# Routed experts of a Flamingo layer: 22 units of 256 tokens recast as 16 of 256 and 6 of 128

**Trace summary.** One profiled execution on the slowest core, in us unless ns is written; L12 is line 12 of the kernel. 1 busy time (PEld: TensorE's weight loads), 2 busy tenths in 40 slices (PEclk: granted clock), 3 DMA queues, 4 the chain that ended last, 5 costly groups with the idle time before them and its releaser, 6 DMA issues.

```text
span 1325.3 us, 21806 instructions
## 1 busy us (share of the span) xinstructions
PE 1260.5 (95%) x7755; PEld 1114.2 (84%) x7755; DVE 919.0 (69%) x1718; ACT 699.6 (53%) x1137; POOL 192.5 (15%) x188
## 2 busy tenths in 40 slices
PE   3889999999999999999999999999999999999992
PEld 3668878887887888788778799999999999999992
DVE  6638765766876566677577774547777777877864
ACT  4547653335664443566543233246666677776750
POOL 3200002520000261000026200450000000000035
PEclk8889999999999999999999999999999999999996
DMA  9100000000000100000220000156666676667654
GB/s 309 50 1 1 0 1 32 1 1 1 1 1 0 33 1 0 1 0 1 69 91 32 0 10 1 61 190 192 210 205 215 208 221 219 209 205 213 207 162 148
DMA packets 60197, 116.12 MB, mean 88 GB/s; under 512 B 5997, under 2 KB 37598, under 8 KB 60126
## 3 DMA queue, kind: packets, MB, share of 16 engines
q1 hardware_dynamic: 55918, 106.80, 25.5%
q0 software_dynamic: 3072, 8.39, 2.0%
q10 hardware_dynamic: 1136, 0.02, 0.0%
HBM read 97.08 MB, written 18.11 MB: 87 GB/s over the span
## 4 chain that ended last, share of the span: by engine, by line
PE 79%; DVE 5%; POOL 4%; ACT 3%; issue 3%; DMA 1%; DVEq 0%; POOLq 0%; SPq 0%; ACTq 0%
PE quad L102 25%; PE quad L103 25%; PE quad L104 25%; POOL expert_in L1759 2%; DVE ring_lo L865 1%; POOL y_high L1752 1%; PE quad L640 1%; DVE racc L875 1%; ACT E L748 1%; PE quad L656 1%; PE quad L1374 1%; ACT E L754 1%; ACT ring_hi L743 1%; DVE E L845 1%; PE quad L648 1%
## 5 line engine op out<-in xcount | busy, mean ns | idle before, releaser
L1498 ACT ACTIVATE act_g<-quad 128x256 f32<-128x256 f32 x240 | 91.7, 383 | 167.9 <-PE quad L104 165.7
L102 PE MATMUL quad<-h_hi,a_hi 128*128 128x256 f32 x576 | 164.8, 286 | 0.7 <-ACT act_g L1498 0.4
L103 PE MATMUL quad<-h_hi,a_lo 128*128 128x256 f32 x576 | 162.7, 283 | 0.0
L104 PE MATMUL quad<-h_lo,a_hi 128*128 128x256 f32 x576 | 162.6, 282 | 0.0
L1564 DVE TENSOR_TENSOR hid<-act_g,quad 128x256 f32<-128x256 f32 x240 | 100.4, 418 | 81.8 <-PE quad L104 77.4
L102 PE MATMUL quad<-ring_hi,v_hi 128*128 128x512 f32 (+1 forms) x312 | 125.8, 403 | 4.2 <-DVE ring_lo L865 4.0
L865 DVE TENSOR_TENSOR ring_lo<-E,ring_hi 128x512 fp32r<-128x512 f32 (+1 forms) x156 | 106.8, 724 | 32.8 <-ACT ring_hi L743 32.8
L748 ACT ACTIVATE E<-E,neg_max 128x2048 f32<-128x2048 f32 (+1 forms) x39 | 78.3, 2008 | 94.5 <-DVE neg_max L854 94.5
L102 PE MATMUL quad<-h_hi,k_hi 128*128 128x512 f32 (+1 forms) x312 | 125.0, 401 | 1.8 <-PEq L305 0.9
L103 PE MATMUL quad<-h_hi,k_lo 128*128 128x512 f32 (+1 forms) x312 | 123.7, 396 | 0.0
L104 PE MATMUL quad<-ring_lo,v_hi 128*128 128x512 f32 (+1 forms) x312 | 123.6, 396 | 0.0
(11 more groups left out here) (241 smaller groups left out, 3334.6 us busy)
## 6 DMA issues: line engine op xcount, KB each, us to landing
w_raw<-in_w SPq DMA_DIRECT2D x138, 512.0 KB, 4.4
ex_rows<-expert_in SPq DMA_DIRECT2D x23, 256.0 KB, 5.7
expert_in<-zeros SPq DMA_DIRECT2D x2, 2816.0 KB, 21.2
expert_out<-y_rows SPq DMA_DIRECT2D x22, 256.0 KB, 3.1
racc<-rinv SPq DMA_DIRECT2D x12, 256.0 KB, 3.9
a_raw<-in_w SPq DMA_DIRECT2D x6, 512.0 KB, 4.9
x_rows<-in_x SPq DMA_DIRECT2D x4, 512.0 KB, 5.8
ctx_rows<-in_ctx SPq DMA_DIRECT2D x3, 512.0 KB, 10.6
```

The costliest lines, as they stand in the source:

```text
L102: nc.tensor.matmul(dst, w_hi, m_hi, start=start, stop=False)
L103: nc.tensor.matmul(dst, w_lo, m_hi, start=False, stop=False)
L104: return nc.tensor.matmul(dst, w_hi, m_lo, start=False, stop=stop)
L1498: nc.scalar.activation(act_g[:, k % HIDDEN], gates[:, k % 2, :], ACT.Silu).then_inc(act_done, 1)
```

**Starting point.**

| | before |
|---|---|
| median of 3 runs | 1322.75 us (1321.86 to 1324.97) |
| profiled execution: time, span | 1327.02 us, 1325.3 us |
| PE busy | 1260.5 us, 95% |
| DVE busy | 919.0 us, 69% |
| ACT busy | 699.6 us, 53% |
| stretch 897.00 to 1289.20 us (the routed units): PE / DVE / ACT busy | 392.09 / 306.86 / 271.24 us of 392.20 |
| same stretch: granted PE clock, DMA share, GB/s | 1.00, 0.66, 205 |

**Reference program.**

```python
flat = layernorm(x).reshape(-1, 256)
out = swiglu(flat, shared_gate, shared_up, shared_down)      # silu(flat @ gate.T) * (flat @ up.T) @ down.T
probs = softmax(flat @ router_w.T)                           # 7 experts
top_vals, top_idx = top_k(probs, 2)
top_vals = top_vals / (top_vals.sum(-1) + 1e-9)
combine = sum(one_hot(top_idx, 7) * top_vals[..., None], axis=1)
for e in range(7):
    routed += combine[:, e:e + 1] * swiglu(flat, routed_gate[e], routed_up[e], routed_down[e])
x = x + tanh(g_ffn) * (out + routed)
```

**Modification.** Of the 22 routed units, 16 stay as they are and six ("S") hold 128 tokens, in the order BBS six times, then four B. An expert's tokens fill whole units of 256; the rest goes to one or two units of 128, or, for the experts with the largest rests, to one more of 256. In an S unit the 128 tokens are stationary and 256 weight columns move, so that a step makes gate and up for 256 hidden columns and the unit has four steps; the hidden tile then has tokens on the partitions and is turned by two transposes on PE before it is split for the down product. The weights of an S unit are as large as those of a B unit, six pieces; a table (piece_at) says which step handles which piece. The routing arithmetic on DVE grows and its last part comes a step later. The unit loop is unrolled.

```diff
-SLOT_UNITS = 2 * S // UW + ROUTED - 1
 HEAD = S // UW - 1
-UNITS = S // UW + SLOT_UNITS
-PLACES = (UNITS - HEAD) * UW
+BIG, SMALL = 2 * S // UW, ROUTED - 1
+KINDS = "A" * HEAD + "BBS" * SMALL + "B" * (BIG - 2 * SMALL) + "L"
+UNITS = len(KINDS)
+SLOT_UNITS = BIG + SMALL
+FILLED = SMALL * P + BIG * UW
+PLACES = FILLED + UW
 MAGIC = float(0x5F3759DF)
...
+def piece_at(u, f):
+
+
+    if u < HEAD - 1 or u + 1 >= UNITS:
+        return None
+    here, then = ((u, i) for i in (4, 5)), [(u + 1, i) for i in range(PIECES)]
+    here = list(here)
+    if KINDS[u] == "S":
+        plan = then[:4]
+    elif KINDS[u - 1] == "S":
+        plan = here + then[:4] + [None, then[4]]
+    elif KINDS[u - 2] == "S":
+        plan = here[1:] + then[:5] + [None, then[5]]
+    else:
+        plan = then + [None, None]
+    return plan[f]
...
     def rows(dram, u):
-        return dram[(u - HEAD) * UW:(u - HEAD + 1) * UW, :].rearrange("(t p) d -> p t d", p=P)
+
+        n = KINDS[:u].count("S")
+        at = n * P if KINDS[u] == "S" else SMALL * P + (u - HEAD - n) * UW
+        return dram[at:at + tiles_of(u) * P, :].rearrange("(t p) d -> p t d", p=P)
 
...
+        def down(k):
+
+            u, f = STEP[k]
+            w, v = weights_of(u), u % 2
+            pe.wait_ge(hi_done, k + 1)
+            pe.wait_ge(lo_done, k + 1)
...
+                weights_ready(u, 2)
+                if u >= 2:
+                    pe.wait_ge(y_added if u - 2 < HEAD else y_rows_done, u - 1)
 
             for i in range(TPU):
                 ts = slice(i * P, (i + 1) * P)
+                at = 2 * f + i if small(k) else f
+                cols = slice(at * D, (at + 1) * D)
+                if small(k):
+                    dst, begin, end = y_out[:, v, 0, :], at == 0, at == FT - 1
...
+        def up_or_gate(k, bank, m):
+            u, f = STEP[k]
+            w = weights_of(u)
+            at = (u if u < HEAD else u % 2) * UW
             for e in range(DH):
-                cols = slice(e * DFF + f * P, e * DFF + (f + 1) * P)
-                ins = split3(nc, gates[:, bank, :], g.w_hi[w][m][:, cols], g.w_lo[w][m][:, cols],
-                             x_hi[:, e, x_at:x_at + UW], x_lo[:, e, x_at:x_at + UW], e == 0, e == DH - 1)
+                if small(k):
+                    cols = slice(e * DFF + f * UW, e * DFF + (f + 1) * UW)
+                    ins = split3(nc, gates[:, bank, :], x_hi[:, e, at:at + P], x_lo[:, e, at:at + P],
+                                 g.w_hi[w][m][:, cols], g.w_lo[w][m][:, cols], e == 0, e == DH - 1)
+                else:
+                    cols = slice(e * DFF + f * P, e * DFF + (f + 1) * P)
+                    ins = split3(nc, gates[:, bank, :], g.w_hi[w][m][:, cols], g.w_lo[w][m][:, cols],
...
+        def turn_hid(k):
+
+            pe.wait_ge(hid_done, k + 1)
+            pe.wait_ge(lo_done, k)
+            for i in range(TPU):
+                ts = slice(i * P, (i + 1) * P)
+                ins = nc.tensor.transpose(hid_turned[:, ts], hid[:, k % HIDDEN, ts], g.ident[:])
+            ins.then_inc(turned_pe, 1)
+
+        def step(k):
+            u, f = STEP[k]
+            if f == 0:
+                weights_ready(u, 0)
+                if u < HEAD:
+                    pe.wait_ge(hand.lo_done, u * UW // CW + 1)
+                else:
+                    pe.wait_ge(x_lo_done, u + 1)
+            if k == 0:
+                pe.wait_ge(hand.x1_done, 3)
+            if k >= 2:
+                pe.wait_ge(act_done, k - 1)
+            up_or_gate(k, k % 2, 0).then_inc(gate_pe, 1)
+            if k >= 2:
+                pe.wait_ge(hid_done, k - 1)
+            if f == 0:
+                weights_ready(u, 1)
+            up_or_gate(k, 2 + k % 2, 1).then_inc(up_pe, 1)
+            if k and small(k - 1):
+                turn_hid(k - 1)
+            if k >= LAG:
+                down(k - LAG)
...
+            if f == (2 if small(k) else 5) and HEAD <= u + 1 < UNITS:
+                x_transposes(u + 1)
...
+        def high(k):
+            if k >= SPLITS:
+                act.wait_ge(down_pe, k + 1 - SPLITS)
+            if small(k):
+                act.wait_ge(turned_pe, SMALLS.index(k) + 1)
+                src = hid_turned
+            else:
+                act.wait_ge(hid_done, k + 1)
+                src = hid[:, k % HIDDEN]
+            nc.scalar.activation(hid_hi[:, k % SPLITS], src, ACT.Copy).then_inc(hi_done, 1)
+
+        def take_y_rows(u):
+
+            n = tiles_of(u)
+            act.wait_ge(down_pe, FIRST[u + 1])
+            act.wait_ge(stored, u * 16)
+            nc.scalar.activation(flat(y_rows[:, 0:n]), outs[:, u % 2, 0:n * D], ACT.Copy).then_inc(y_rows_done, 1)
+
...
+        def step(k):
+            u, f = STEP[k]
+            if k >= 2 and small(k - 2):
+                high(k - 2)
+            if k >= HIDDEN:
+                act.wait_ge(hid_done, k + 1 - HIDDEN)
+            act.wait_ge(gate_pe, k + 1)
+            nc.scalar.activation(act_g[:, k % HIDDEN], gates[:, k % 2, :], ACT.Silu).then_inc(act_done, 1)
+            if f == LAG and u > HEAD:
+                take_y_rows(u - 1)
+            if u == HEAD and f == 5:
+                act.wait_ge(y_added, HEAD)
+                act.sem_inc(y_rows_done, HEAD)
+            if k == 21:
+                act.wait_ge(max_done, 1)
+                nc.scalar.activation(flat(probs[:]), flat(probs[:]), ACT.Exp).then_inc(exp_done, 1)
+            if k and not small(k - 1):
+                high(k - 1)
+            if k in (10, 12, 14):
+                hand.high_columns(act, (k - 8) // 2)
+            if f == (3 if small(k) else 6) and HEAD <= u + 1 < UNITS:
+                x_high(u + 1)
+            if piece_at(u, f):
+                weight_piece(nc, a, act, "high", g, *piece_at(u, f))
 
...
+        def low(k):
+
+            dve.wait_ge(hi_done, k + 1)
+            src = hid_turned if small(k) else hid[:, k % HIDDEN]
+            nc.vector.tensor_tensor(hid_lo[:, k % SPLITS], src, hid_hi[:, k % SPLITS].bitcast(F32), ALU.subtract
+                                    ).then_inc(lo_done, 1)
 
...
+        def step(k):
+            u, f = STEP[k]
+            if k >= 2 and small(k - 2):
+                low(k - 2)
+            if k and piece_at(*STEP[k - 1]):
+                weight_piece(nc, a, dve, "low", g, *piece_at(*STEP[k - 1]))
+            dve.wait_ge(act_done, k + 1)
+            dve.wait_ge(up_pe, k + 1)
+            nc.vector.tensor_tensor(hid[:, k % HIDDEN], act_g[:, k % HIDDEN], gates[:, 2 + k % 2, :], ALU.mult
+                                    ).then_inc(hid_done, 1)
+            if f == (3 if small(k) else 6) and HEAD <= u + 1 < UNITS:
+                x_low(u + 1)
+            if k and not small(k - 1):
+                low(k - 1)
+            if f == LAG and 1 <= u <= HEAD:
+                add_shared(u - 1, u - 1)
...
+            if k == 28:
+                units_each()
+            if k == 29:
+                units_spared()
+                units_small()
+            if k == 30:
+                units_up_to()
+                first_places()
+            if k == 31:
+                places()
+            if k == 33:
+                unit_experts()
+            if k == 35:
+                shares()
...
-                nc.vector.scalar_tensor_tensor(after[:, 0:ROUTED], total, float(j * UW), after[:, 0:ROUTED],
-                                               ALU.is_gt, ALU.add)
+                nc.vector.scalar_tensor_tensor(full, total, float(j * UW), full, ALU.is_ge, ALU.add)
+            dve.drain()
+            nc.vector.scalar_tensor_tensor(rest[:, 0:ROUTED], full, -float(UW), total, ALU.mult, ALU.add)
+            dve.drain()
+
+        def units_spared():
+
+            left, key = rest[:, 0:ROUTED], over[:, 0:ROUTED]
+            nc.vector.reduce_sum(spare[:], left, AX.X)
+            nc.vector.scalar_tensor_tensor(key, left, 8.0, numbers[:, 0:ROUTED], ALU.mult, ALU.subtract)
+            dve.drain()
+            nc.vector.tensor_scalar(spare[:], spare[:], 1.0 / UW, None, ALU.mult)
+            nc.vector.tensor_tensor(above[:], key.unsqueeze(1).broadcast_to([P, ROUTED, ROUTED]),
+                                    key.unsqueeze(2).broadcast_to([P, ROUTED, ROUTED]), ALU.is_gt)
+            dve.drain()
+            nc.vector.reduce_sum(key, above[:], AX.X)
+            dve.drain()
+            nc.vector.tensor_scalar(limit[:, 0:ROUTED], key, spare[:], None, ALU.is_lt)
+            dve.drain()
+
+        def units_small():
+
+            left, given = rest[:, 0:ROUTED], limit[:, 0:ROUTED]
+            nc.vector.tensor_scalar(over[:, 0:ROUTED], left, 0.0, None, ALU.is_gt)
+            nc.vector.tensor_tensor(units[:, 0, 0:ROUTED], units[:, 0, 0:ROUTED], given, ALU.add)
+            dve.drain()
+            nc.vector.scalar_tensor_tensor(over[:, 0:ROUTED], left, float(P), over[:, 0:ROUTED], ALU.is_gt, ALU.add)
+            dve.drain()
+            nc.vector.tensor_tensor(given, over[:, 0:ROUTED], given, ALU.mult)
```

(203 more changed lines are left out.)

144 lines of the change are left out of this document (22 added, 122 removed).

**Predicted.** TensorE alone was taken to bound the routed units. The sum was 1322.75 - 48 (small units and loop) + 17.5 (routing, handovers, late pieces), or about 1292.5 us; the predicted time was 1293 us, range 1281 to 1307 us.

**After the run.** Faster: a run takes 1.7% less time than it did.

The changed kernel takes 1301.41 us (median of four runs, 1300.97 to 1302.61), the kernel before 1323.86 us beside it: ratio 0.9834, 95% interval 0.9815 to 0.9853, or some 22 us faster (19 to 24 by the interval). The profiled execution took 1302.61 us, with a span of 1300.8 us; PE was busy for 1219.6 us of it, 40.9 us less than before. The work up to the counting of the tokens is the same in all kernels here, and the counting starts at 823.0 to 827.4 us in the profiled executions. From the first counting matmul to the end of the span it was 497.9 us before (from 827.4 us) and is 473.9 us now (from 827.0 us), 24 us less.

The account below looks back on a forecast made before the run.

Parts of the forecast that it names:

- The saving of 47 us: In the routed units, each of six small units takes 9.6 us of TensorE, 7.8 us less than before; 47 us together.
- The handovers: At six small units' ends, the fourth weight piece is split late and TensorE idles 1.5 us each, 9 us.
- Late weight pieces: In the routed units, 18 pieces pass in 44.4 us instead of 52, buffer rounds nearly even with TensorE; 4 us allowed.
- The later routing: Before the first routed unit, about 19 more small VectorE operations and placing one step later delay the scatter about 4.5 us.
- The loop's overhead: In the routed units, the loop's own overhead, about 1 us in all, goes.

**Why the prediction was right on the direction, and short on what comes back.**

The forecast was 1293 us with a range of 1281 to 1307 us; the changed kernel took 1301.4 us. It was faster as forecast, by 22 us and not by 30.

**The main cause.** The kernel is 22 us faster because the change removes half the matmuls of six units, and TensorE was the limit of that stretch: busy for 392.1 of 392.2 us before. With the small units turned back into large ones, and everything else of the change kept, the kernel took 1330.7 us against 1301.4, so that they are worth some 28 us; the longer routing takes back the rest. That is less than their 47 us because a small unit has four steps where a large one has eight, but six pieces of weights to be split beside it all the same, so that ScalarE's and VectorE's work crowds at its end and TensorE stands still. With the next unit's input taken up one step earlier in the small units, and the finished rows and the hidden tile put behind the weight piece at their end, the time fell by 13 us, to 1288.1 us.

**The saving of 47 us: right.** A small unit was counted as 72 matmuls at 0.118 us and ten transposes at 0.11 us, 9.6 us in place of 17.4. With pieces and input moved a step earlier and weight loads of half the bytes (the routed results were then other numbers), a group of two large units and a small one took 44.5 us, and 44.4 had been counted; TensorE had no gap, and the kernel took 1281.0 us. In that run the form with tokens stationary and weights moving cost nothing of its own on TensorE.

**The handovers: the right mechanism, the wrong size.** Where a small unit gives over to the next large one, the prediction expected TensorE to wait for the next unit's fourth weight piece, split in the small unit's last step behind two copies, and allowed 1.5 us at each of six places, 9 us in all. By the distance of the matmuls' starts, the gaps for input and piece cost 2.15 us per handover, 12.9 us. The piece alone cost less than allowed, 1.2 us; what was missing is that the input's own split is late as well (0.95 us). Nor did the prediction see that VectorE takes the hidden tile's low part ahead of the piece. "PE is the *only* engine that reorders", the Trainium skill says (TensorE: Matmul & The Clock Gate, Step-by-step: what each phase is for). The trace agrees for ScalarE: at one handover it began the piece at 992.35 us, after the rows of the unit before (991.39) and the input (991.87), though the load had landed at 991.66.

**The clock: left out.** At three of the six handovers the granted clock fell behind the gaps. The lines of the three stretches (us, PE, PEld, DVE, ACT, POOL busy, clock, DMA share, GB/s):

```profile
995.35:998.76 3.41, 3.33 (x15) 3.37 (x16) 1.20 (x3) 0.87 (x2) 0.00 (x0) 0.50 0.57 171
1090.92:1094.34 3.42, 3.42 (x18) 3.42 (x17) 1.80 (x3) 0.50 (x2) 0.00 (x0) 0.50 0.56 164
1138.71:1142.12 3.41, 3.41 (x16) 3.41 (x17) 1.41 (x3) 0.71 (x2) 0.00 (x0) 0.50 0.63 199
```

Matmuls of 256 columns then follow each other by 0.21 us instead of 0.12, at 1.2 GHz instead of 2.4. From the up product behind the gaps to the next unit's transposes it took 13.7 and 13.8 us with the b weights and 14.1 us with the a weights, where at other handovers, at full clock, it took 12.2 and 12.6 us: 4.7 us in all. Before, 15 such matmuls cost 1.4 us, all at the start of the routed work, which the changed kernel begins at full clock. In the kernel with the other order, with 0.86 us left of the gaps, the clock fell at no handover, nor did it in the groups without gaps. The Trainium skill puts it this way (Perfetto Trace Analysis, Matmul Optimizations): "it's important that matmuls execute back-to-back in batches"; the three handovers agree, and at the other three the same gaps left the clock at full.

**Late weight pieces: not what cost time here.** 4 us had been allowed for them, and no such cost was found, so that this allowance covered by luck a part of what the handovers and the clock took. With loads of half the bytes in the changed kernel, ScalarE waited for no load, and five groups still took 238.2 us against 239.0. The rounds of the three buffers (load, split, load again), counted as nearly even with TensorE, do hold up the work once the handover is cleared by moving the pieces earlier: with pieces and input a step earlier ScalarE waited 51 us for loads instead of 26, and halving the bytes took that kernel from 1294.4 to 1281.0 us.

**The later routing: right.** 4.5 us had been estimated for some 19 more VectorE operations and a step. From the first of the 32 matmuls that count the tokens to the first scatter it took 14.2 us before (827.4 to 841.6) and 19.2 us after (827.0 to 846.2), 5.0 us more; the first routed matmul came 4.8 us later, 74.5 us behind the counting against 69.7. The kernel with all units large was 0.46% slower than before, some 6 us (4 to 8), and 4 us slower from the counting on in the profiled executions.

**The loop's overhead: wrong, and small.** About 1 us had been expected back from the unrolling, for which no row had been given. The unrolled units take 17.36 and 17.46 us by turns (a few up to 17.6), as in the loop, and 21 of them took 366.8 us against 365.7.

**The sum.** The forecast's own terms give 1292.25 us, where it says about 1292.5. In the two profiled executions, from the counting of the tokens on, the gain is 24.0 us. Of 47 us saved, 4.8 go to the later start, 12.9 to the gaps, 3.3 to the clock (4.7 less the 1.4 of before), 0.4 to one wait of a turned hidden tile and 0.7 to the stretch behind the last copy of rows (36.5 us against 35.8), which leaves 24.9 us. The medians differ by 22 us (19 to 24); what lies between is not assigned. The forecast of 30 us had put the handovers 4 us too low and the clock at nothing, had taken 4 us for late pieces that did not cost it, and had expected 1 us back from the loop.

**What to carry to other kernels.**

When a unit of work is made shorter on the bottleneck engine but carries the same work for its helpers, count the helpers' work step by step at the end of the short unit, not its average: VectorE was busy for 79% of the stretch here, and the gaps came all the same. Put what the next unit needs first at the head of each helper engine's list, ahead of copies of finished results. Moving the weight pieces a step earlier instead shifted the pressure to the load buffers. With the next input taken up a step earlier in both, the change of order gained 13 us here, and the earlier pieces 7 us.

**What the runs showed of the hardware.**

Two gaps of 0.8 and 1.0 us of idle TensorE, with 0.7 us of matmuls between them, stood ahead of each fall of the granted clock to 0.50, for 3.4 us, at three of six handovers. The gaps alone don't decide it: at the other three they were the same and the clock stayed at 1.00, and with loads of half the bytes and the same gaps it fell at four of six. Otherwise unexpected was that 21 units as straight code ran no faster than in the hardware loop, 366.8 against 365.7 us.
